# Operand scratch in channel order, a prologue through memory, and one product to a step, in a relative-position attention layer

## What was changed

- The channels of the Q and K projections are put in the order half, head, channel. The scratch holds, for each channel, its three pieces side by side, so that one write fills all pieces that hold one part (two for the part used twice, by a broadcast of the source), and one load takes the 24 rows of any range of heads of one half.
- Before the loop the first group's rows take the same way through the scratch; those of K are written and loaded by ScalarE's queue, the others by SyncE's. The late input batches are issued after the first part of the position term. The last loads of the position rows are one load for each half.
- TensorE runs 32 more throw-away transposes (`keep_warm`) after the transposes of `xnT`, and two after each of the 24 early maxima tiles that no other product follows; `v`, `r`, `kf`, `m0` and `kv` of the first batch go between these tiles.
- `PLAN` moves `xnT`, `q`, `k`, `kf` and `kv` to other places of the batch.
- The Newton steps of the later batches' normalisation go from VectorE to GpSimd; GpSimd splits q and k before it mixes tokens.
- In the loop, SyncE issues the reciprocal sums' write and the loads of the attention output after the first slab, not before it.

```diff
 PLAN = {
-    0: [("xaT", "next"), ("xnT", "next"), None],
-    1: [None, None, ("q", "next")],
-    2: [None, ("m1", "this"), None],
-    3: [("k", "next"), None, None],
-    4: [("inv", "prev"), None, None],
+    0: [("xaT", "next"), None, None],
+    1: [("q", "next"), None, None],
+    2: [("k", "next"), ("m1", "this"), None],
+    4: [("xnT", "next"), ("inv", "prev"), None],
     5: [None, ("o0", "end"), None],
     6: [("r", "next"), ("m2", "this"), None],
-    7: [None, ("kf", "next"), None],
+    7: [("kf", "next"), None, None],
     8: [("v", "next"), None, None],
     9: [("out", "prev"), ("o1", "end"), None],
-    10: [("kv", "next"), ("m3", "this"), None],
+    10: [None, ("m3", "this"), None],
+    11: [("kv", "next"), None, None],
     13: [("o2", "end"), None, None],
     14: [None, ("m0", "next"), None],
 }
...
             return not isinstance(v, int) or v > 0
-        def slab_loads(g, b):
-            return 64 * (b + (g > 0))
-        def direct(eng, operand, of, base, src, part, signal):
-            for row, a in enumerate(of):
-                if a == part:
-                    for p in range(2):
-                        first = HALF * p + base + row * HD
-                        eng.dma_start(operand[first:first + HD, 0:2, :].bitcast(fp32),
-                                      src[HALF * p:HALF * p + 2 * HD, part, :].bitcast(fp32)).then_inc(signal, 16)
+        def slab_loads(b):
+            return 64 * (b + 1)
+        def by_head(tensor):
+            return tensor.rearrange("(p h r) t -> p r h t", p=2, r=KREL)
+        def load_rows(eng, operand, base, tensor, heads, signal):
+            for p in range(2):
+                first = HALF * p + base
+                eng.dma_start(operand[first:first + KREL, heads, :].bitcast(fp32),
+                              by_head(tensor)[p, :, heads]).then_inc(signal, 16)
+        def write_part(eng, tensor, src, of, part, signal):
+            slots = [a for a, which in enumerate(of) if which == part]
+            step = slots[1] - slots[0] if len(slots) > 1 else 1
+            rows_of_part = tensor.rearrange("(c a) t -> c a t", a=NPROD)[:, slots[0]:slots[-1] + 1:step, :]
+            eng.dma_start(rows_of_part, src[:, part:part + 1, :].bitcast(fp32).to_broadcast([P, len(slots), T])).then_inc(signal, 16)
         def settle(eng):
...
         @block.sync
         def _(sp):
-            def spread(dst, src, of, signal):
-                dst = dst.rearrange("(p g a c) t -> a (p g) c t", p=2, g=G, a=NPROD)
-                for row, a in enumerate(of):
-                    sp.dma_start(dst[row], src[:, a, :].bitcast(fp32)).then_inc(signal, 16)
             def write_scratch(n):
-                spread(scratch[n], parts[n], (Q_PARTS, K_PARTS)[n], scratch_written[n])
-            by_head = scratch.rearrange("n (p g r h) t -> n p g r h t", p=2, g=G, r=KREL)
-            rel_by_head = rel_scratch.rearrange("(p g r h) t -> p g r h t", p=2, g=G, r=KREL)
+                for part in range(2):
+                    write_part(sp, scratch[n], parts[n], (Q_PARTS, K_PARTS)[n], part, scratch_written[n])
             def load_slab(g):
-                hs = slice(2 * g, 2 * g + 2)
                 for n, operand in enumerate((Q, K)):
-                    for p in range(2):
-                        sp.dma_start(operand[HALF * p:HALF * p + KREL, hs, :].bitcast(fp32),
-                                     by_head[n, p, g]).then_inc(slab_loaded[g], 16)
+                    load_rows(sp, operand, 0, scratch[n], slice(2 * g, 2 * g + 2), slab_loaded[g])
             def load_m(g, b):
...
                     sp.dma_start(K[first:first + KROWS - KREL, hs, :].bitcast(fp32),
                                  kr_sb[:, None, :].to_broadcast([KROWS - KREL, hs.stop - hs.start, T])).then_inc(signal, 16)
-            def load_qrel(gs, signal):
-                for g in gs:
-                    for p in range(2):
-                        first = HALF * p + KREL
-                        sp.dma_start(Q[first:first + KREL, 2 * g:2 * g + 2, :].bitcast(fp32),
-                                     rel_by_head[p, g]).then_inc(signal, 16)
+            first, others = slice(0, 2), slice(2, H2)
             sp.wait_ge(kr_loaded, 16)
-            load_krel(slice(0, 2), krel_loaded[0])
+            load_krel(first, krel_loaded[0])
             sp.dma_start(w_sb[:, W_V:, :], weights[:, W_V:, :]).then_inc(weights_loaded, 16)
+            sp.wait_ge(rel_high_ready, 1)
+            write_part(sp, rel_scratch, rel_parts, Q_PARTS, 0, rel_written)
             sp.dma_start(x_all[:, EARLY:], x[EARLY:].rearrange("b (j p) c -> p b j c", p=P)).then_inc(x_late_loaded, 16)
-            for part, done in enumerate((rel_high_ready, rel_parts_ready)):
-                sp.wait_ge(done, 1)
-                direct(sp, Q, Q_PARTS, KREL, rel_parts, part, qrel_loaded[0])
-            for part, done in enumerate((high_ready, parts_ready)):
-                sp.wait_ge(done[0], 1)
-                direct(sp, Q, Q_PARTS, 0, parts[0], part, first_loaded)
-            write_scratch(0)
-            spread(rel_scratch, rel_parts, Q_PARTS, rel_written)
-            sp.wait_ge(parts_ready[1], 1)
-            write_scratch(1)
-            load_krel(slice(2, H2), krel_loaded[1])
-            sp.wait_ge(rel_written, 16 * NPROD)
-            load_qrel(range(1, G), qrel_loaded[1])
-            for n in range(2):
-                sp.wait_ge(scratch_written[n], 16 * NPROD)
-            for g in range(1, G):
-                load_slab(g)
+            sp.wait_ge(rel_parts_ready, 1)
+            write_part(sp, rel_scratch, rel_parts, Q_PARTS, 1, rel_written)
+            sp.wait_ge(high_ready[0], 1)
+            write_part(sp, scratch[0], parts[0], Q_PARTS, 0, scratch_written[0])
+            sp.wait_ge(parts_ready[0], 1)
+            write_part(sp, scratch[0], parts[0], Q_PARTS, 1, scratch_written[0])
+            sp.wait_ge(rel_written, 32)
+            load_rows(sp, Q, KREL, rel_scratch, first, qrel_loaded[0])
+            sp.wait_ge(scratch_written[0], 32)
+            load_rows(sp, Q, 0, scratch[0], first, slab_loaded[0])
+            sp.wait_ge(scratch_written[1], 32)
+            load_slab(1)
+            load_krel(others, krel_loaded[1])
+            load_rows(sp, Q, KREL, rel_scratch, others, qrel_loaded[1])
+            load_slab(2)
+            load_slab(3)
             load_m(0, 0)
             def body(kind, b):
                 if kind != "first":
                     write_o(3, b - 1)
                     load_sums(b - 1)
-                load_m(1, b)
                 if kind == "last":
+                    load_m(1, b)
                     write_inv(b - 1)
                     load_o(b - 1)
                     load_m(2, b)
...
                     load_m(3, b)
                     return
                 for g in range(G):
-                    if positive(b) or g > 0:
-                        sp.wait_ge(slab_loaded[g], slab_loads(g, b))
-                        settle(sp)
+                    sp.wait_ge(slab_loaded[g], slab_loads(b))
+                    settle(sp)
+                sp.wait_ge(parts_ready[0], b + 2)
+                settle(sp)
+                write_scratch(0)
+                load_m(1, b)
+                sp.wait_ge(parts_ready[1], b + 2)
+                settle(sp)
+                write_scratch(1)
                 for n in range(2):
-                    sp.wait_ge(parts_ready[n], b + 2)
-                    settle(sp)
-                    write_scratch(n)
-                    if n == 0 and kind != "first":
-                        write_inv(b - 1)
-                if kind != "first":
-                    load_o(b - 1)
-                load_m(2, b)
-                for n in range(2):
-                    sp.wait_ge(scratch_written[n], 16 * NPROD * (b + 2))
+                    sp.wait_ge(scratch_written[n], 32 * (b + 2))
                     settle(sp)
                 slab(0, b + 1)
+                if kind != "first":
+                    write_inv(b - 1)
+                    load_o(b - 1)
                 write_o(0, b)
+                load_m(2, b)
                 slab(1, b + 1)
                 write_o(1, b)
                 if kind != "first":
...
                 head = 4 * g + MAX_HEADS[tile % 4]
                 n = b * 4 * STEPS + tile
                 if tile % 16 == 0:
-                    if positive(b):
-                        pe.wait_ge(slab_loaded[g], slab_loads(g, b))
-                    elif g > 0:
-                        pe.wait_ge(slab_loaded[g], slab_loads(g, 0))
-                        pe.wait_ge(krel_loaded[1], 32)
-                        pe.wait_ge(qrel_loaded[1], 32 * (G - 1))
-                    else:
-                        pe.wait_ge(krel_loaded[0], 32)
-                        pe.wait_ge(qrel_loaded[0], 2 * 16 * NPROD)
-                        pe.wait_ge(first_loaded, 2 * 2 * 16 * NPROD)
+                    pe.wait_ge(slab_loaded[g], slab_loads(b))
```

(57 more changed lines are left out.)

## The computation

```python
xn = layernorm(x)                       # over the 128 channels
# attention branch, on layernorm(xn) * g + b
q, k, v = heads((layernorm(xn) * ln_g + ln_b) @ w_qkv + b_qkv)
scores = q @ k.T * scale + rel_bias[i - j]      # sinusoidal in i - j, through w_rel
att = softmax(scores) @ v @ w_out + b_out
# feed-forward branch, on xn and xn shifted by one token
r = sigmoid(mix(xn, mu_r) @ W_r.T)
ffn = r * (square(relu(mix(xn, mu_k) @ W_k.T)) @ W_v.T)
out = x + att + ffn
```

## Baseline

| | before |
|---|---|
| median of the runs | 474.29 us (473.91 to 477.53) |
| profiled execution, own time | 476.3 us |
| its span | 474.3 us |
| TensorE busy | 420.4 us (89%) |
| VectorE busy | 358.3 us (76%) |
| ScalarE busy | 330.1 us (70%) |
| GpSimd busy | 178.4 us (38%) |
| DMA moved | 44.75 MB, mean 94 GB/s |

### Its profile

The page is one execution under the profiler, slowest core; times in us unless marked ns, Lnnn a source line. Parts: engine busy times, 40 slices in busy tenths (PEclk is TensorE's granted clock), DMA queues, the critical chain, the costliest instruction groups (busy, mean ns, idle before and its releaser), DMA issues.

```text
span 474.3 us, 9465 instructions
## 1 busy us (share of the span) xinstructions
PE 420.4 (89%) x2484; PEld 173.2 (37%) x2484; DVE 358.3 (76%) x665; ACT 330.1 (70%) x644; POOL 178.4 (38%) x291
## 2 busy tenths in 40 slices
PE   5485999998998999999999999899999899898884
PEld 3243434333343334333443335333433244333322
DVE  6975587887788787887788687878788778899501
ACT  2210487787787877787778787787778777787762
POOL 3272531537063614635153715543363616001000
PEclk9755599999999999999999999999999999999979
DMA  7565024111531145112622154113621153111000
GB/s 206 140 209 158 2 91 136 57 58 46 183 115 60 59 134 172 66 57 69 184 73 69 43 176 136 57 59 97 196 74 56 43 181 101 57 60 50 23 1 22
DMA packets 29372, 44.75 MB, mean 94 GB/s; under 512 B 5393, under 2 KB 12945, under 8 KB 29355
## 3 DMA queue, kind: packets, MB, share of 16 engines
q1 hardware_dynamic: 28923, 44.21, 29.7%
q10 hardware_dynamic: 432, 0.33, 0.3%
HBM read 19.53 MB, written 23.04 MB: 90 GB/s over the span
## 4 chain that ended last, share of the span: by engine, by line
PE 74%; DVE 11%; SPq 7%; issue 3%; ACT 2%; DMA 1%; DVEq 0%; ACTq 0%
PE av_ps L584 28%; PE max_ps L558 27%; DVE negmax L808 10%; PE sh_ps L490 7%; PE sh_ps L495 5%; PE sc_ps L572 4%; PE sh_ps L485 3%; SPq L295 2%; SPq L281 2%; PE sh_ps L527 2%; ACT probs L648 1%; SPq L388 1%; SPq L381 1%; DMA K<-scratch 1%; DMA kr_sb<-k_rel 1%
## 5 line engine op out<-in xcount | busy, mean ns | idle before, releaser
L808 DVE TENSOR_REDUCE negmax<-max_ps 128x1 f32<-128x512 f32 x512 | 323.3, 681 | 84.6 <-PE max_ps L558 81.9
L648 ACT ACTIVATE probs<-sc_ps 128x512 f32<-128x512 f32 x512 | 271.3, 604 | 57.9 <-PE sc_ps L572 56.0
L558 PE MATMUL max_ps<-K,Q 48*128 48x512 f32 x512 | 197.7, 469 | 23.4 <-DVE negmax L808 18.2
L572 PE MATMUL sc_ps<-Q,K 50*128 50x512 f32 x512 | 193.1, 457 | 1.8 <-ACT probs L648 1.8
L558 PEld LDWEIGHTS max_ps<-K,Q 48*128 48x128 f32 x512 | 87.4, 190 | 165.0 <-DVE negmax L808 140.2
L584 PE MATMUL av_ps<-probs,V 128*32 128x512 f32 x1024 | 139.0, 615 | 4.0 <-ACT probs L648 4.0
L572 PEld LDWEIGHTS sc_ps<-Q,K 50*128 50x128 f32 x512 | 84.5, 186 | 14.1 <-ACT probs L648 8.8
L940 POOL TENSOR_TENSOR V<-v_stage,row_sb 128x32 f32<-128x32 f32 x128 | 28.1, 251 | 102.5 <-PE av_ps L584 77.9
L1000 POOL TENSOR_TENSOR oT<-oC,invC 128x512 f32<-128x512 f32 x7 | 9.0, 1283 | 83.3 <-DMA invC<-inv_scratch 83.3
L584 PEld LDWEIGHTS av_ps<-probs,V 128*32 128x32 f32 x1024 | 20.4, 108 | 37.6 <-ACT probs L648 30.7
L715 ACT CAST nm_rows<-sh_ps 16x128 fp32r<-16x128 f32 x32 | 8.0, 252 | 26.9 <-PE sh_ps L527 26.9
(11 more groups left out here) (76 smaller groups left out, 303.2 us busy)
## 6 DMA issues: line engine op xcount, KB each, us to landing
o_scratch<-o_raw SPq DMA_DIRECT2D x28, 256.0 KB, 2.0
scratch<-parts_q SPq DMA_DIRECT2D x24, 256.0 KB
scratch<-parts_k SPq DMA_DIRECT2D x24, 256.0 KB
Q<-scratch SPq DMA_DIRECT2D x62, 96.0 KB
K<-scratch SPq DMA_DIRECT2D x62, 96.0 KB
out<-y_sb SPq DMA_DIRECT2D x8, 256.0 KB, 2.2
oC<-o_scratch SPq DMA_DIRECT2D x7, 256.0 KB, 4.7
invC<-inv_scratch SPq DMA_DIRECT2D x7, 256.0 KB, 5.9
```

What stands on the lines that cost most here:

```text
L558: nc.tensor.matmul(max_ps[:, bank(tile), :], Q[part, head // 2, i * P:(i + 1) * P], K[part, head // 2, :], start=True, stop=True).then_inc ...
L572: nc.tensor.matmul(sc_ps[:, bank(4 * s + i), :], K[part, head // 2, kt * P:(kt + 1) * P], Q[part, head // 2, :], start=True, stop=True).th ...
L648: nc.scalar.activation(probs[:, (4 * s + i) % RING, :], sc_ps[:, bank(4 * s + i), :], ACT.Exp, scale=SCALE).then_inc(probs_ready, 1)
L808: nc.vector.tensor_reduce(negmax[:, g % 2, col:col + 1], max_ps[:, bank(tile), :], AX.X, ALU.max, negate=True).then_inc(rows_maxed, 1)
```

## A guess before measuring

TensorE together with VectorE was taken to set the loop's pace, a step being about 2.8 us. The sum was 474.3 - 7 (loop) - 2 (earlier start) - 4 (clock) = 461.5 us as written, range 452 to 471.

## Timing with the edit

The kernel now needs 2.9% more time.

The kernel became slower: 489.69 us median (488.37 to 492.81) against 474.65 us for the kernel before beside it (four runs of each), 15.0 us more; the ratio on record is 1.0293 with a 95% interval of 1.0245 to 1.0342. The prediction was 461.5 us.

The account below looks back on a forecast made before the run.

Parts of the forecast that it names:

- 7 us from the loop: In the loop: separating products that share an interval between `av_ps` passes saves 7 us over the batches with a full plan.
- 2 us from an earlier start of the early tiles: Before the loop: the 4.63 us wait for the second group's rows goes, first maxima tile about as early; 2 us.
- 4 us from the clock: At the loop's start: added transposes bring full clock before it, so two steps cost about 4 us less.
- its way to 481 us: Rival: late output loads hold TensorE about 2 us in six batches, transposes fail and delay tiles; 481 us, slower 0.07.
- the 1.1 us of the estimate: In the loop: estimated saving for one batch from separating products that fall between the same two `av_ps` passes.
- the danger: In six batches: output loads behind the first slab land too late for `out` in step 9, holding TensorE about 2 us.

## Afterwards

### Why the prediction was wrong

The prediction was 461.5 us, as a sum of 7 us from the loop, 2 us from an earlier start of the early tiles and 4 us from the clock (the three taken from 474.3 make 461.3). The kernel took 489.69 us, 15 us more than before.

- **The main cause is the pairs of throw-away transposes between the early maxima tiles** (the 24 tiles of scores formed before the loop, which VectorE reduces to row maxima). The prediction said that the added transposes should bring full clock before the loop, and gave them a gain of 4 us. They cost 13.7 us: the kernel after with the pairs alone taken out took 475.97 us, and the kernel before with the pairs alone put in took 488.71 us, 13 us more than without. At the granted clock of 0.50 a pair takes 0.69 us and a tile with its pair 1.34 us, where in the kernel before VectorE set the pace with 0.60 us a tile (16 reductions in 9.65 us). For 19 pairs that makes 14.1 us, as an estimate. They also put off the loop's first `av_ps` pass (the products of a step with V), and with it the rise of the clock: it rose at 70.3 us, in the kernel before at 59.3.
- **The step that failed there** is the one from "more work on TensorE" to "full clock"; what the pairs cost if the clock stays low was put at nothing in the sum. A row of the kernel before spoke against it, and the prediction quoted it: from 50 to 60 us TensorE was busy 9.85 of 10 us at a mean clock of 0.54. In the kernel after it was busy 10.00 of 10 us at 0.50 from 30 to 60 us. That the transposes fail to raise the clock and delay the tiles was named in the prediction, but only as a part of its way to 481 us, which needed a late output as well. No run had full clock when the first scores started, so whether that would have given the 4 us is not shown.
- **The wait for the first rows was not bridged.** The 32 transposes ended at 18.7 us, the rows came at 25.26 us, and the clock fell at 22.5 us. With 96 of them it held until 40.4 us, and the time was still 482.15 us, because the pairs stayed; with 96 and no pairs it was 474.49 us.
- **The 2 us from an earlier start.** The first tile did start 2.65 us earlier (25.26 us), through memory and all, and the wait of 4.63 us for the second group went. In the other traces with the rows on this way it started between 25.29 and 27.67 us, so 2.65 us is the best of them. But three products moved between the tiles take 2.07 us each at the low clock, so without the pairs the scores started at 48.48 us, 0.2 us earlier than before. Made in the wait for the first rows instead, these products let the scores start at 42.40 us and the kernel, without the pairs, take 468.52 us.
- **The 7 us from the loop were not there.** A batch took 52.4 us, before 52.0. Two pairs that shared the stretch between two `av_ps` passes were separated as said, `m1` from `k` and `kf` from `v` (`xnT` and `q` had stretches of their own before as well). But `kf` and `kv` were put right behind the transposes `m2` and `m3` of the row maxima, where a product waits for VectorE to read the one PSUM bank: 4.15 and 4.19 us in place of 2.91 each, 2.5 us a batch. The prediction looked at what the change separates and not at what it puts together. What it relieves gave more than the 1.1 us of the estimate: with the load of the third group's maxima rows moved ahead of the output write in the queue, three stretches fell from 3.82, 4.15 and 4.46 us to 3.38, 2.99 and 3.41, 2.6 us a batch. In all, with that load moved, the change's order of products (the table `PLAN`) gives 51.7 us a batch and that of before 52.1, so the term was 0.4 us a batch, not 1.1; with no product behind `m2` and `m3` a batch took 50.3 us.
- **The output loads, issued behind the first group's rows (the first slab),** were named as the danger, for the product `out`. `out` did not wait; the rows of the third group's maxima (from `m2`), which stand behind them in the same queue, came late. With the pairs taken out a batch took 52.1 us, and 51.7 with that load issued earlier (the times, 475.97 and 473.83 us, are too near each other to tell apart alone). With the table of before and no pairs the same order cost 36.7 us: 512.16 us against 475.44 with the load moved.

### What to carry to other kernels

Throw-away work that is to hold the clock has to be short against the engine that sets the pace, at the low clock too; ask from a row at the low clock what it costs if the clock stays down. Where products share one PSUM bank, count which ones a new order puts next to each other, and behind whose reader, before counting what it separates. In a queue that issues in order, a wait holds everything behind it: look at what stands behind a moved transfer, not only at that transfer.

### What the runs showed of the hardware that was not expected

TensorE's recorded busy time does not tell its clock: 10.00 us of 10 at 0.50 (1.2 GHz) for 30 us on end in the kernel after, and a fall from 1.00 at 40.4 us in a stretch busy throughout, with 96 transposes ahead of it. What came before a change of clock, in the traces: 32 unbroken 128x128 transposes, behind a wait, started at 26.1 us and the clock rose at 29.0 us, before they ended; it fell at 42.6 us, among the 48-row tiles behind them, with products between. In all fourteen traces the rise for the loop came between 0.4 and 5.1 us after the start of the first `av_ps` pass (69.9 and 70.3 us in the kernel after, 49.6 and 50.9 us in the one that starts its loop earliest), whatever was put ahead. Why these passes and not the tiles is not settled by these runs.

The Trainium skill, page "TensorE: Matmul & The Clock Gate", section "Part 1: The HAM clock gate (the "warmup" mystery)", says that the low clock is the default and that activity releases it. The run with the transposes behind the wait agrees with that (0.50 at 26.1 us, where they start, and 1.00 from 29.0 us); the rows busy 10.00 us of 10 at 0.50 show that the profile's busy time alone is no measure of that activity.
